# A selective-scan block in a four-part transformer kernel: first decays in PSUM, B and C rows by halves, products and one normalisation moved, down products split 4+2

**Profiler page.** The page is one execution under the profiler, slowest core; times in us unless marked ns, Lnnn a source line. Parts: engine busy times, 40 slices in busy tenths (PEclk is TensorE's granted clock), DMA queues, the critical chain, the costliest instruction groups (busy, mean ns, idle before and its releaser), DMA issues.

```text
span 902.3 us, 16326 instructions
## 1 busy us (share of the span) xinstructions
PE 821.5 (91%) x6056; PEld 710.5 (79%) x6056; DVE 661.2 (73%) x1117; ACT 521.1 (58%) x987; POOL 465.2 (52%) x512
## 2 busy tenths in 40 slices
PE   5789599888879998997999999999999999997897
PEld 3557478768767687886899999899999989997676
DVE  6998999999997756557666676766667666675644
ACT  6567799999974221115556656555565655654222
POOL 4330599989984621425645565464555555532100
PEclk9899799999989999999999999999999999999999
DMA  7435441211110310472111110111111011202100
GB/s 245 161 118 159 134 188 59 55 56 51 48 36 1 104 37 1 141 307 76 48 36 48 36 37 13 35 48 36 48 36 36 13 36 48 75 1 75 52 25 24
DMA packets 29693, 62.76 MB, mean 70 GB/s; under 512 B 2672, under 2 KB 15760, under 8 KB 29104
## 3 DMA queue, kind: packets, MB, share of 16 engines
q1 hardware_dynamic: 29616, 61.72, 20.6%
HBM read 47.92 MB, written 13.80 MB: 68 GB/s over the span
## 4 chain that ended last, share of the span: by engine, by line
PE 60%; DVE 6%; ACT 2%; POOL 2%; issue 1%; POOLq 0%; ACTq 0%; DVEq 0%
PE psum L310 18%; PE psum L311 17%; PE psum L312 17%; PE psum L984 6%; POOL weighted L1960 1%; DVE neg_max L1732 1%; PE psum L971 1%; DVE oT_lo L1752 1%; ACT probs L1311 1%; ACT oT_hi L1328 1%; DVE hid_lo L1698 1%; DVE f_tanh L1650 1%; PE psum L730 1%; DVE stats L1400 0%; DVE xn L1408 0%
## 5 line engine op out<-in xcount | busy, mean ns | idle before, releaser
L1865 POOL TENSOR_SCALAR probs<-probs,row_inv 128x128 f32<-128x128 f32 (+7 forms) x128 | 96.4, 753 | 182.4 <-DVE row_inv L1738 182.3
L1960 POOL TENSOR_TENSOR weighted<-states,rows 128x512 f32<-128x512 f32 x128 | 157.0, 1262 | 10.2 <-DVE states L1588 7.1
L1322 ACT ACTIVATE pT_hi<-psum 128x512 fp32r<-128x512 f32 (+1 forms) x192 | 87.3, 490 | 100.5 <-PE psum L984 100.4
L1311 ACT ACTIVATE probs<-psum,neg_max 128x128 f32<-128x128 f32 (+7 forms) x128 | 95.0, 742 | 23.8 <-DVE neg_max L1732 19.6
L1746 DVE TENSOR_TENSOR pT_lo<-psum,pT_hi 128x512 fp32r<-128x512 f32 (+1 forms) x192 | 100.6, 551 | 10.9 <-ACT pT_hi L1322 9.8
L725 PE MATMUL psum<-ident,scaledT 128*128 128x128 f32 x496 | 81.9, 290 | 22.1 <-DVE states L1588 14.2
L1732 DVE TENSOR_REDUCE neg_max<-psum 128x1 f32<-128x128 f32 (+7 forms) x128 | 95.5, 747 | 7.9 <-PE psum L971 7.3
L1190 ACT ACTIVATE decay<-dt,aneg 128x512 f32<-128x512 f32 x128 | 91.6, 717 | 14.4 <-DVE states L1588 12.1
L984 PE MATMUL psum<-ident,probs 128*128 128x128 f32 x576 | 85.4, 275 | 6.7 <-DVE pT_lo L1746 5.8
L310 PE MATMUL psum<-pT_hi,v_hi 128*128 128x256 f32 x320 | 89.1, 278 | 1.6 <-DVE pT_lo L1746 1.6
L312 PE MATMUL psum<-pT_hi,v_lo 128*128 128x256 f32 x320 | 89.4, 279 | 0.0
(11 more groups left out here) (198 smaller groups left out, 2266.4 us busy)
## 6 DMA issues: line engine op xcount, KB each, us to landing
rows<-bc_dram SPq DMA_DIRECT2D x33, 256.0 KB, 3.2
xn<-q_dram SPq DMA_DIRECT2D x16, 512.0 KB, 4.1
idx<-in_indices SPq DMA_DIRECT2D x8, 688.0 KB, 4.8
wq_raw<-in_Wq SPq DMA_DIRECT2D x8, 512.0 KB, 3.9
q_dram<-qstage SPq DMA_DIRECT2D x1, 4096.0 KB, 13.4
q_dram<-qstage SPq DMA_DIRECT2D x1, 3072.0 KB, 13.0
wgu_hi<-wgu_dram SPq DMA_DIRECT2D x2, 1376.0 KB, 6.7
wgu_lo<-wgu_dram SPq DMA_DIRECT2D x2, 1376.0 KB, 8.6
```

The costliest lines, as they stand in the source:

```text
L1311: nc.scalar.activation(dst, src, ACT.Exp, bias=neg_max[:, h, i:i + 1], accum_out=row_sum[:, h, i:i + 1]).then_inc(exp_done, 1)
L1865: nc.gpsimd.tensor_scalar(pr, pr, row_inv[:, h, i:i + 1], 0.0, ALU.mult, ALU.add).then_inc(normed, 1)
L1960: nc.gpsimd.tensor_tensor(weighted[c], state(j), rows[s % 3][:], ALU.mult).then_inc(weighed, 1)
```

**Starting point.**

| | before |
|---|---|
| median of 3 runs | 906.63 us (904.35 to 908.11) |
| profiled execution, its own time | 904.36 us |
| its span | 902.3 us |
| PE busy | 821.5 us (91%) |
| VectorE (DVE) busy | 661.2 us (73%) |
| ScalarE (ACT) busy | 521.1 us (58%) |
| GpSimd (POOL) busy | 465.2 us (52%) |
| first scan starts, last one starts | 101.7 us, 278.3 us |

**Task.**

```python
x = x + mamba(layernorm(x))      # the scan, d = 512 channels, S = 16 states
x = x + ffn(layernorm(x))        # 256 -> 688 -> 256, weights looked up in a table of 16 values
x = x + attention(layernorm(x))  # 16 heads of 128
x = x + ffn(layernorm(x))

# mamba, after in-projection, convolution and silu (xc), W_x, softplus (dt):
def step(h, ins):
    u_t, dt_t, B_t, C_t = ins
    dA = exp(dt_t[:, :, None] * A)
    h = dA * h + dt_t[:, :, None] * B_t[:, None, :] * u_t[:, :, None]
    return h, einsum('bds,bs->bd', h, C_t)
# ffn: down(silu(gate(x)) * up(x))
```

**Change tried.** The decays of steps 0 to 3 are written to PSUM banks 4 to 7. The B and C rows are computed, copied, stored and transposed by halves of the tokens, and the loads and stores around them are put in another order. dt*x of channel tiles 0 and 1 is formed before the scan for the first half alone; the second half of all four tiles is formed inside the scan, at steps 10, 14, 18 and 22. The layer-norm scaling of the first four token tiles of the second norm is done by ScalarE instead of VectorE, which needs a shift that GpSimd makes. The down products of token tiles 4 to 7 are issued as hidden tiles 0 to 3 and then 4 and 5, instead of 0 to 4 and then 5, in both feed-forward parts.

```diff
+        def decay_at(j):
+            return psum[:, 4 + j] if j < CT else decay[j % 3]
...
+        def store_bc(e, n):
+            e.wait_ge(bc_copied, n + 1)
+            cols = slice(n * HALF, (n + 1) * HALF)
+            e.dma_start(bc_dram[:, cols], bc[:, cols]).then_inc(bc_stored, 16)
...
             spill(e, 10)
-            e.wait_ge(bc_copied, 1)
-            e.dma_start(bc_dram, bc[:]).then_inc(bc_stored, 16)
+            store_bc(e, 0)
             spill(e, 11)
-            e.wait_ge(idx_cast, NBUILD)
             e.wait_ge(bc_stored, 16)
             e.wait_ge(xz_made, 2 * CT)
-            e.wait_ge(weight_made, NBUILD)
             e.dma_start(rows[2][:], bc_dram[0, 0:HALF].rearrange("(o t) -> o t", o=1).broadcast_to(
                 [P, HALF])).then_inc(ld["b_row"], 16)
-            load_rows(e, 0)
             load_rows(e, 1)
+            e.wait_ge(idx_cast, NBUILD)
             spill(e, 12)
             spill(e, 13)
+            e.wait_ge(weight_made, NBUILD)
+            load_rows(e, 0)
+            store_bc(e, 1)
             load_rows(e, 2)
             e.wait_ge(dt_done, CT)
-            e.wait_ge(bc_turned, 1)
+            e.wait_ge(bc_turned, 2)
+            e.wait_ge(bc_stored, 32)
             all_spilled(e)
             load_ffn_weights(e, 0)
...
@@ -672,8 +681,7 @@
                 mm = product(e, psum[0:2 * NS, BC_SLOT + n], [
                     (cut(wx, slice(None), c, slice(R, R + 2 * NS)),
                      cut(inner, slice(None), c, slice(n * BANK, (n + 1) * BANK))) for c in range(CT)])
-                if n == NB - 1:
-                    mm.then_inc(xd_made, 1)
+                mm.then_inc(xd_made, 1)

...
-            def turn_bc():
-                e.wait_ge(bc_copied, 1)
-                for t in range(NT):
-                    mm = e.transpose(psum[:, 5, t * NS:(t + 1) * NS], bc[0:NS, t * P:(t + 1) * P], ident[0:NS, 0:NS])
+            def turn_bc(n):
+                e.wait_ge(bc_copied, n + 1)
+                if n:
+                    e.wait_ge(bct_copied, 1)
+                for t in range(n * HB, (n + 1) * HB):
+                    mm = e.transpose(psum[:, 4, t * NS:(t + 1) * NS], bc[0:NS, t * P:(t + 1) * P], ident[0:NS, 0:NS])
                 mm.then_inc(bc_turned, 1)
...
             def turn_dtu_late(k):
-                e.wait_ge(dtu_done, CT + 2)
+                e.wait_ge(dtu_done, 2 * CT)
                 if k < 2:
-                    e.wait_ge(weight_lo, NBUILD)
+                    e.wait_ge(scanned, CT)
                 else:
                     e.wait_ge(dtu_copied[1], 2 + k - 1)
...
@@ -717,10 +727,7 @@
                 s, c = divmod(j, CT)
                 if c == 0:
                     e.wait_ge(scaled, HB * s)
-                if j == CT + 1:
-                    e.wait_ge(bct_copied, 1)
-                if j >= CT + 2:
-                    e.wait_ge(scanned, j - 1)
+                e.wait_ge(scanned, j - CT + 1 if j < CT + 2 else j - 1)
...
@@ -772,16 +779,19 @@
             dt_raw(2)
             made(11)
             dt_raw(3)
-            x_dbl_rows(1)
             made(12)
             made(13)
-            turn_bc()
+            turn_bc(0)
+            x_dbl_rows(1)

             e.wait_ge(consts_cast, 2)
             e.wait_ge(relu_done, CT)
             e.wait_ge(softp_done, CT)
-            for c in range(CT):
-                turn_dtu(c)
+            turn_dtu(0)
+            turn_dtu(1)
+            turn_bc(1)
+            turn_dtu(2)
+            turn_dtu(3)
             turn_drive(CT)
             turn_drive(CT + 1)
...
             for i in range(4, NT):
-                down(i, range(FM - 1))
+                down(i, range(FM - 2))
             for i in range(4, NT):
-                down(i, (FM - 1,))
+                down(i, range(FM - 2, FM))
...
+        def normalise(e, L, g):
+            e.wait_ge(ln_shift, 4 * L + g + 1)
+            for i in (2 * g, 2 * g + 1):
+                nc.scalar.activation(xn[:, i], res[:, i], ACT.Identity, bias=shift[:, i:i + 1],
+                                     scale=rstd[:, i:i + 1]).then_inc(ln_xn, 1)
...
@@ -1076,7 +1092,14 @@
                 if m == 0:
                     nc.scalar.activation(dtin[0][:, 0, 0:TOK], two(X_SLOT), ACT.Copy).then_inc(xd_hi, 1)
                 else:
-                    nc.scalar.activation(bc[:], two(BC_SLOT)[0:2 * NS], ACT.Copy).then_inc(bc_copied, 1)
+                    cols = slice((m - 1) * HALF, m * HALF)
+                    nc.scalar.activation(bc[:, cols], psum[0:2 * NS, BC_SLOT + m - 1], ACT.Copy).then_inc(bc_copied, 1)
+
+            def bct_copy(n):
+                e.wait_ge(bc_turned, n + 1)
+                at = slice(n * HB, (n + 1) * HB)
+                nc.scalar.activation(bct[:, at].rearrange("p t n -> p (t n)"), psum[:, 4, n * HB * NS:(n + 1) * HB * NS],
+                                     ACT.Copy).then_inc(bct_copied, 1)
...
@@ -1169,25 +1192,27 @@
             decayed(1)
             logarithm(1)
             magnitude(2)
+            x_dbl_high(1)
             high(11)
             magnitude(3)
             decayed(2)
             decayed(3)
-            x_dbl_high(1)
+            high(12)
+            high(13)
             logarithm(2)
             logarithm(3)
-            high(12)
-            high(13)
-            e.wait_ge(bc_turned, 1)
-            nc.scalar.activation(bct[:].rearrange("p t n -> p (t n)"), psum[:, 5, 0:NT * NS],
-                                 ACT.Copy).then_inc(bct_copied, 1)
+            bct_copy(0)
+            x_dbl_high(2)
+            bct_copy(1)
...
             def decay_of(j):
                 s, c = divmod(j, CT)
                 half = s // NS
-                if j >= 3:
+                if j < CT:
+                    e.wait_ge(*((bct_copied, 2), (bc_copied, 2), (weight_lo, NBUILD - 1), (weight_lo, NBUILD))[j])
+                if j >= CT + 3:
                     e.wait_ge(scanned, j - 2)
-                nc.scalar.activation(decay[j % 3], dt[:, c, half * HALF:(half + 1) * HALF], ACT.Exp,
+                nc.scalar.activation(decay_at(j), dt[:, c, half * HALF:(half + 1) * HALF], ACT.Exp,
                                      scale=aneg[:, c, s % NS:s % NS + 1]).then_inc(decay_done, 1)
...
             def scale(q):
@@ -1195,7 +1220,6 @@
                 half, n = divmod(s, NS)
                 if s == 1:
                     e.wait_ge(dtu_turned, CT)
-                    e.wait_ge(bct_copied, 1)
                 elif s < NS:
                     e.wait_ge(dtu_copied[k // 2], k % 2 + 1)
...
-            decay_of(0)
-            decay_of(1)
-            decay_of(2)
-            scale(HB)
-            scale(HB + 1)
-            decay_of(3)
-            scale(HB + 2)
-            scale(HB + 3)
+            for j in range(CT):
+                decay_of(j)
...
+            decay_of(4)
             for k in (2, 3):
                 nc.scalar.activation(dtuT[0][:, k], psum[:, k], ACT.Copy).then_inc(dtu_copied[1], 1)
+            decay_of(5)
             for j in range(STEPS):
                 s, c = divmod(j, CT)
-                if 1 <= j < STEPS - 3:
+                if j == 1:
+                    decay_of(6)
+                if CT <= j < STEPS - 3:
                     decay_of(j + 3)
                 if j + 2 * HB < HB * 2 * NS:
                     scale(j + 2 * HB)
@@ -1238,6 +1262,8 @@
                     copy_late(TURNS[j - 1])
                 if j - 1 in BACK:
                     inner_high(e, BACK[j - 1])
+                if c in (0, 2) and s == NS + 11:
+                    normalise(e, 1, c // 2)
                 if c == 0 and s in (NS + 12, NS + 13):
                     turned_high(e, 1, s - NS - 12)
...
             mask(13)
             low(11)
             relu_part(3)
-            dt_times_x(0, 0, 2)
-            dt_times_x(1, 0, 2)
+            dt_times_x(0, 0, 1)
+            dt_times_x(1, 0, 1)
+            low(12)
+            low(13)
             add_parts(2)
             add_parts(3)
             dt_times_x(2, 0, 1)
             dt_times_x(3, 0, 1)
-            low(12)
-            low(13)

...
-                nc.vector.tensor_tensor_scan(state(j), decay[j % 3], drive[j % 2] if s else first_drive[:, c],
+                nc.vector.tensor_tensor_scan(state(j), decay_at(j), drive[j % 2] if s else first_drive[:, c],
...
                 if j == 2:
                     copy_turned(0)
                     copy_turned(1)
-                if j in (10, 14):
-                    dt_times_x(j // CT, 1, 2)
+                if j in (10, 14, 18, 22):
+                    dt_times_x((j - 10) // CT, 1, 2)
...
                     add_out(e, s - NS - 6)
                 if c == 2 and s in (NS + 7, NS + 9):
                     ln_statistics(e, 1, (s - NS - 7) // 2, lambda i: (res1, i + 1))
-                if c == 0 and s == NS + 11:
-                    ln_normalise(e, 1, 0)
-                    ln_normalise(e, 1, 1)
                 if c == 2 and s in (NS + 12, NS + 13):
```

(43 more changed lines are left out.)

**After the run.** Run time went down by 1.3%.

The changed kernel takes 894.52 us (median), the kernel before 905.94 us (one more run of it is counted now than in the table of the time before); the ratio is 0.9866, 95% interval 0.9839 to 0.9892. Faster, by about 11 us or 1.3%. One of the four runs of the changed kernel was slow (1023.51 us at a mean granted clock of 0.75, against 0.99 in the others) and is left out of the ratio. The profiled executions took 904.36 and 894.44 us, with spans of 902.3 and 892.6 us, so the two traces have 9.7 us between them to explain.

What follows compares the result with a forecast made beforehand. All three places were taken to lie on the path to the end, PE staying busy nearly throughout after the scan. 4.3 + 2.5 + 4.5 = 11.3 us, less 1.3 us: 906.6 - 10.0 = 896.6 us, between 892 and 902 us.

Steps and rivals of the forecast that it cites:

- the second half: Second half of the scan: four normalisations leave VectorE (4.2 us) for idle ScalarE; with GpSimd nearly full, 2.5 us counted.
- the down products: Second down products: waiting for the fourth tile frees nearly all of 2.71 us and about 2 us of 3.07 us: 4.5 us.
- the 1.3 us taken off for new waits: Allowance subtracted from the 11.3 us sum for new waits between the three coupled engines in the scan.
- The first four scans: Scan steps 0 to 3: decay in PSUM instead of SBUF, about 1.25 us each instead of 2.2 us; 3.8 us less.
- The start of the scan: Ahead of step 0: B row by halves about 3 us earlier, decays then set the start; about 2 us earlier.
- The forecast's own terms of the start, 3.8 + 2 - 1.2: Scan: 3.8 us from decays in PSUM, 2 us earlier start, at least 1.2 us of added products; net given as 4.3 us.
- The first half gives back 2.0 us: Steady scan: dt*x halves moved inside cost at least 1.2 us, since VectorE, ScalarE and GpSimd have no slack.
- The doubt that GpSimd becomes the bound: Strongest counter-case: ScalarE's in-order queue and GpSimd bounding the second half lose some 10 us, for 908 us; no separate chance.

**Why the prediction was right, and which steps missed.**

The forecast was 896.6 us (892 to 902) and the measured time 894.52 us, from 905.94 us. The main cause is the scan, whose last step starts 7.4 us earlier (270.9 instead of 278.3 us); with the down products in their old order the kernel took 2.55 us more. That the total came so near is partly luck. Step 64 came 4.0 us earlier (4.3 forecast), the second half gained 3.4 us (2.5) and the down products 2.55 us (4.5), and the 1.3 us taken off for new waits did not come on top of these: about 10 us in both sums, by errors that cancel.

**The first four scans: right.** The forecast was that a scan with decay and first drive both in SBUF is slow, 2.2 us against 1.22 us, and that a decay in PSUM saves 3.8 us over four. It saved 3.8 us (step 0 to step 4 in 5.97 us instead of 9.80 us). With the decays alone put back in SBUF the four took 2.26 us each, step 64 came 3.7 us later and the kernel took 896.63 us. The reason is GpSimd: with the decays in SBUF and the first scan held until GpSimd had made all drives, the two scans that began while GpSimd idled took 1.2 us each, and the next, beside its work, 2.23 us. The same shows in dt*x (two products 1.30 us alone, 2.36 us beside first_drive), and VectorE's layer-norm scaling, 0.40 us at its shortest and 1.10 us in the mean, is in line with it. The Trainium skill, page "SBUF — State Buffer", section "Who interferes with whom", says that a VectorE instruction with two SBUF inputs contends with GpSimd's reads, and that whoever comes first holds the port while the other waits; by that rule the scan and dt*x wait, and these traces agree for both.

**The start of the scan: right in size, wrong in what sets it.** About 2 us earlier was forecast for the B row by halves and half-width dt*x, with the decays setting the start; it was 2.2 us. The B row did let GpSimd begin 2.85 us earlier (97.46 instead of 100.31 us). But the first decay and the first drive were ready by 99.0 us, and the scan began at 99.49 us, when VectorE had finished its last dt*x product. That product took 1.76 us instead of 0.69 us, because the earlier first_drive now ran beside it: a term that the forecast did not have. The forecast's own terms of the start, 3.8 + 2 - 1.2, add up to 4.6 and not 4.3 us.

**The first half gives back 2.0 us, 1.2 us were forecast: under-sized in this trace.** The four products inside the scan took 2.15, 1.07, 1.12 and 0.75 us, 5.1 us, where two had taken 0.69 and 0.99 us; GpSimd is busy for 73.99 of the 77.84 us of this stretch. The same four products took 3.9 us in another trace with the same code up to step 64, and the stretch from step 4 to step 64 took 76.3 us instead of 77.8 us, so the loss lies between 0.5 and 2.0 us over the traces. Forming tiles 0 and 1 whole before the scan gave 894.24 us, no different from the changed kernel: no gain of this part of the change is shown.

**The second half: mechanism right, 2.4 to 3.4 us instead of 2.5 us.** 2.5 us were counted for the four normalisations that left VectorE, and 3.4 us came (step 64 to step 127 in 87.6 us instead of 91.0 us, and 91.0 us again with them put back). Both traces of 91.0 us had PE at half clock for 6.8 us in this stretch, the changed kernel for 3.4 us; two other traces with 6.8 us and the normalisations on ScalarE took 88.6 us, which leaves 2.4 us. The doubt that GpSimd becomes the bound was sound: it is busy for 24.84 of the last 25 us of the scan. With the normalisations put back the median was only 1.0 us higher, within the scatter of the runs.

**The down products: the wait was right, the net was not.** 4.5 us were forecast for 2 us and 2.7 us of waiting; the waits shrank by 1.9 and 2.7 us, 4.6 us. Missed was what the new order costs: among the products of the last two hidden tiles it changes seven times between a 128-row and a 48-row tile, and each change costs PE about 0.2 us. With one change these products took 3.0 us, with seven 4.2 us, in each part. With the old order put back the kernel took 897.07 us, so 4+2 is worth 2.55 us net. With all 128-row products ahead of all 48-row ones it took 890.15 us; 1.8 us of the 4.7 us between the two traces are the down products, 2.0 us lie in attention and 0.9 us ahead of the edit. The Trainium skill, page "TensorEngine Tiling (Array Packing)", section "Key Properties", says that a change of the tiling mode drains TensorE; a gap at changes of height and at no change of PSUM bank agrees with that, while no run here looks at the mode itself.

**The clock: not in the forecast.** In the kernel before the granted clock stood at half speed (1.2 GHz) for 3.4 us soon after PE's 3.07 us wait, within a fully busy stretch of PE (clock 0.88 over 341.6 to 356 us). In the changed kernel that stretch is gone (1.00), and one of the same length appears in the first 40 us of attention, where PE was busy for only 0.44 of 2 us just ahead of it (clock 0.96; 1.00 before). Half speed for 3.4 us costs up to 1.7 us where PE is the bound. At the down products it cost 1.5 us: the kernel with the old order put back had the same wait (3.08 us) and the full clock behind it, and the same 72 products took 8.90 us instead of 10.42 us. So the wait alone does not bring the half speed. The first row maximum to the last tanh, whose code is the same in all kernels, took 481.0 us before, 481.5 us in both kernels with decays in SBUF and 481.1 us with the 128-row products first, all with clock 1.00 at its start; it took 482.9 to 483.1 us in the changed kernel and the three others, all with 0.96. That is most of the 2.1 us lost in attention, and it takes back what the down products had gained by the clock. What places such a stretch was not tried.

**What to carry to other kernels.**

- VectorE instructions that read two SBUF operands can cost nearly double or more while GpSimd works (scan 2.2 against 1.2 us, multiplication up to 2.15 against 0.69 us). Put one operand in PSUM, or move the work to ScalarE, or let it run before GpSimd starts; moving it into a stretch in which GpSimd is nearly always busy (dt*x here) gave no gain that these runs can show.
- When a product over uneven hidden tiles is split to start earlier, keep tiles of one height together: the split won 4.6 us of waiting and lost about half of that to seven changes of height in each part.
- A gain of one or two microseconds can be hidden or doubled by where a half-speed stretch of PE lands. Compare the granted clock of the same stretch in both traces before giving the difference a cause.

**What was not expected of the hardware.**

- A change between a 128-row and a 48-row product costs PE about 0.2 us (starts 0.21 and 0.23 us apart instead of 0.12 and 0.12). From 48 to 128 rows it is the same within 0.02 us (0.20 and 0.23).
- A VectorE instruction beside GpSimd can take over twice its time: a dt*x product of 128x512 took 2.15 us, another 0.69 us. Shifts of a few tenths of a microsecond change the price: the last two products before the scan took 2.36 us where GpSimd began 0.26 us behind them, and 3.43 us in another trace where it began 0.08 us ahead of them. GpSimd is held up too: an instruction of first_drive took 3.59 us beside VectorE's multiplications in one trace, and the next ones 1.26 us each.
- Half-speed stretches of 3.4 us move with small shifts of the program: with nearly the same idle ahead (PE busy 0.65 of 2 us in the kernel before, 0.44 of 2 us in the changed one) the clock stayed at full speed in the one and fell in the other. Busy time by stretch, first of the kernel before, then of the changed one:

```profile
425.00:427.00 2.00, 0.65 (x6) 0.68 (x7) 1.66 (x5) 1.20 (x2) 0.00 (x0) 1.00 0.00 0
427.00:429.00 2.00, 2.00 (x20) 2.00 (x18) 1.79 (x6) 1.33 (x4) 1.86 (x2) 1.00 0.00 0
```

```profile
415.00:417.00 2.00, 0.44 (x4) 0.47 (x5) 1.75 (x3) 1.15 (x2) 0.16 (x1) 1.00 0.00 0
417.00:419.00 2.00, 2.00 (x15) 2.00 (x14) 1.77 (x6) 1.39 (x5) 1.65 (x2) 0.68 0.00 0
419.00:421.00 2.00, 2.00 (x11) 2.00 (x11) 0.14 (x2) 0.00 (x0) 1.16 (x2) 0.50 0.07 18
```
